# The end of the second attention and the start of the expert blocks: the last features' sum moved behind the list, sums over tiles in memory of their own, token numbers multiplied by ScalarE, expert weights loaded per block

## The diff under test

- In the last step `add_features` is not done; it runs behind the last operation of the list. The store of that last base is issued later, and the scatters, not the gathers, wait for it.
- In the step before the last, the attention state's sum after the last tile, which no later step reads, and its two matmuls are left out.
- `w2_early` lies below the attention's buffers, so that `e_w2` starts there and `in_tile`, `upto` and the others behind it lie elsewhere than before; the scan no longer waits for the last store of features.
- `hot_id` is made by ScalarE, tile by tile (32 operations of 128 x 39) with `tok_id` as the scale, where VectorE did 4 operations of 128 x 312.
- W1 isn't kept in SBUF: each block's W1 is loaded from DRAM into one of 4 buffers (39 loads of 1 MB) once its expert is known, and ScalarE copies nothing. In the place of W1's early loads, half of W2 is loaded early and half after the last logits.

```diff
@@ -208,10 +208,13 @@
         hot_block = sb("hot_block", [P, 2, CT, NB1], f16, on=l1r)
         hot_id = sb("hot_id", [P, 2, CT, NB1], f16, on=l1r)
         l1r.close()
-        w1_now = sb("w1_now", [P, 2, K, F])
-        e_w1 = sb("e_w1", [P, E, K, F])
-
-
+        below_w1 = sb("below_w1", [P, 2 * K * F])
+        w1_now = sb("w1_now", [P, OB, K, F])
+
+
+        EARLY = 4
+        l1b = ExitStack()
+        w2_early = sb("w2_early", [P, EARLY, M, C], on=l1b)
         l1a = ExitStack()
         xa = sb("xa", [P, GT, C], on=l1a)
         aT = sb("aT", [P, K, GN], on=l1a)
@@ -230,10 +233,11 @@
         below = sb("below", [P, P], bf16, on=l1a)
         ones_b = sb("ones_b", [P, P], bf16, on=l1a)
         iota_row, iota_block = sb("iota_row", [P, P], f16, on=l1a), sb("iota_block", [P, NB1], on=l1a)
-        tok_id = sb("tok_id", [P, T], f16, on=l1a)
+        tok_id = sb("tok_id", [P, T], on=l1a)
         restart = prob
         feat_gb, featT = a_out, aT
         l1a.close()
+        l1b.close()
         e_w2 = sb("e_w2", [P, E, M, C])
 
 
@@ -284,7 +288,7 @@
         scattered = [sem(f"scattered{u}") for u in range(2)]
         turned, pT_made, hid_ready, hid_made, f_ready, yT_made, yt_ready, f_made = (
             sem("turned"), sem("pT_made"), sem("hid_ready"), sem("hid_made"), sem("f_ready"), sem("yT_made"), sem("yt_ready"), sem("f_made"))
-        ew1_in = sem("ew1_in")
+        w1_in = w_in + [sem(f"w1_in{a}") for a in range(2, OB)]
         x_back, a_in, keep_made = [sem(f"x_back{n}") for n in range(4)], sem("a_in"), sem("keep_made")
         l_row_step = sem("l_row_step")
         aT_ready, aT_made, mid_ready, mid_made, q2_ready, q2_made, v2_ready, v2_made, k2_ready, k2_made, kk_ready, kk_made = (
...
@@ -472,30 +490,52 @@
                 sp.wait_ge(scattered[u], F0_ROWS[u])
             x_again(3)
             sp.wait_ge(f_made, PV * VISITS)
-            for e in range(E):
-                sp.dma_start(e_w1[:, e], d['ew1'][:, e]).then_inc(ew1_in, 16)
+            for e in range(EARLY):
+                sp.dma_start(e_w2[:, e], d['ew2'][:, e]).then_inc(ew2_in, 16)
+
+            def store_base(g):
+                sp.wait_ge(fg_step, 2 * g)
+                sp.dma_start(out_v[:, bass.ds((g - 1) * GT, GT)], X[:, bass.ds((g - 1) * GT, GT)]).then_inc(base_stored, 16)
 
             def store_step(g, u=None):
                 if isinstance(g, int) and g == 0:
                     return
-                sp.wait_ge(fg_step, 2 * g)
-                sp.dma_start(out_v[:, bass.ds((g - 1) * GT, GT)], X[:, bass.ds((g - 1) * GT, GT)]).then_inc(base_stored, 16)
+                if not (isinstance(g, int) and g == G):
+                    store_base(g)
                 sp.wait_ge(xn_made, GT * (norms(g)[2] + 1))
                 sp.wait_ge(tanh_made, g)
                 sp.dma_start(feat_v[:, bass.ds((g - 1) * GT, GT)], feat_n[:]).then_inc(feat_stored, 16)
 
             steps(sp, store_step)
             sp.wait_ge(feat_stored, 16 * G)
-            sp.wait_ge(base_stored, 16 * G)
+            sp.wait_ge(base_stored, 16 * (G - 1))
 
             sp.dma_start(gamma_col[:], d['gamma']).then_inc(l1_small, 16)
             sp.dma_start(beta_col[:], d['beta']).then_inc(l1_small, 16)
             sp.dma_start(b1_cols[:], d['b1_1']).then_inc(l1_small, 16)
             sp.dma_start(o_b2[:], d['L1_ffn_b2'].rearrange("(a e) c -> a e c", a=1).to_broadcast([P, E, C])).then_inc(l1_small, 16)
             sp.wait_ge(logit_made, G)
-            for e in range(E):
+            for e in range(EARLY, E):
                 sp.dma_start(e_w2[:, e], d['ew2'][:, e]).then_inc(ew2_in, 16)
-            sp.wait_ge(ew1_in, 16 * E)
+            sp.wait_ge(s_step, SLOTS1)
+            def load_block(n, a, i):
+                if not (isinstance(n, int) and n < OB):
+                    sp.wait_ge(o_mid_ready, M // 2 * (n - OB + 1))
+                e = sp.value_load(expert_of[0:1, bass.ds(n, 1)], min_val=0, max_val=E - 1)
+                sp.dma_start(w1_now[:, a], d['ew1'][:, bass.ds(e, 1)].rearrange("p e k f -> p (e k) f")).then_inc(w1_in[a], 16)
+
+            for a in range(2):
+                load_block(a, a, 0)
+            store_base(G)
+            for a in range(2, OB):
+                load_block(a, a, 0)
+            with sp.Fori(1, NB1 // OB) as i:
+                for a in range(OB):
+                    load_block(OB * i + a, a, i)
+            for n in range(NB1 // OB * OB, NB1):
+                load_block(n, n % OB, n // OB)
+            for a in range(OB):
+                sp.wait_ge(w1_in[a], (16 * VISITS if a < 2 else 0) + 16 * ((NB1 + OB - 1 - a) // OB))
             for u in range(2):
                 sp.wait_ge(scattered[u], F0_ROWS[u] + 16 * ((NB1 + 1 - u) // 2))
 
...
@@ -664,7 +692,7 @@
             steps(pool, pool_step)
 
             pool.wait_ge(feat_stored, 16 * G)
-            pool.wait_ge(base_stored, 16 * G)
+            pool.wait_ge(base_stored, 16 * (G - 1))
             pool.wait_ge(s_step, SLOTS1 + 5)
 
             def gather1(n):
@@ -682,6 +710,7 @@
             for n in range(OB):
                 gather1(n)
             pool.wait_ge(s_step, SLOTS1 + 7)
+            pool.wait_ge(base_stored, 16 * G)
             for n in range(NB1):
                 if n + OB < NB1:
                     gather1(n + OB)
@@ -873,15 +902,14 @@
 
             steps(act, act_step)
 
-            def copy_w1(n, u):
-                e = act.value_load(expert_of[0:1, bass.ds(n, 1)], min_val=0, max_val=E - 1)
-                nc.scalar.activation(w1_now[:, u], e_w1[:, bass.ds(e, 1)].rearrange("p e k f -> p (e k) f"), ACT.Copy).then_inc(w1_copied, 1)
-
-            act.wait_ge(ew1_in, 16 * E)
-            act.wait_ge(s_step, SLOTS1)
-            act.wait_ge(pack_ready, T // CT)
-            for n in range(2):
-                copy_w1(n, n)
+            act.wait_ge(s_const, 7)
+            for c in range(T // CT):
+                act.wait_ge(block_hot, c + 1)
+                if c >= 2:
+                    act.wait_ge(pack_ready, c - 1)
+                for t in range(CT):
+                    at = c * CT + t
+                    nc.scalar.activation(hot_id[:, c % 2, t], hot_block[:, c % 2, t], ACT.Identity, scale=tok_id[:, at:at + 1]).then_inc(id_hot, 1)
 
             def act_block(n, u, pair):
                 act.wait_ge(o_b1_made, n + 1)
@@ -890,8 +918,6 @@
                         act.wait_ge(o_mid_ready, M // 2 * n + m // 2 + 1)
                     nc.scalar.activation(o_midT[:, u, m], bank[1 + m // 2][:, (m % 2) * P:(m % 2 + 1) * P], ACT.Relu,
                                          bias=o_b1[:, u, m:m + 1]).then_inc(o_midT_made, 1)
-                if not (isinstance(n, int) and n >= NB1 - 2):
-                    copy_w1(n + 2, u)
 
             blocks1(act, act_block)
 
@@ -1417,7 +1443,7 @@
                     sb_row = l1_row(h // GB, 3).rearrange("p b c -> p (b c)")
                     scaled_norm(tiles_of(h), feat_tiles, h // GB, 2, [sb_row] * GT, feat_tiles, n_x, 2 * g - 1, (fg_step, 2 * h))
 
-                def add_features():
+                def add_features(h=h):
                     nc.vector.tensor_tensor(feat_gb[:], feat[:], all_tiles(h, 4), ALU.mult).then_inc(fg_step, 1)
                     dve.wait_ge(fg_step, 2 * h + 1)
                     nc.vector.tensor_tensor(x_of(h), x_of(h), feat_gb[:], ALU.add).then_inc(fg_step, 1)
@@ -1432,7 +1458,7 @@
                     if isinstance(g, int) and g < 2:
                         dve.wait_ge(x_back[2 + g], 16)
                     ln_stats(tiles_of(g + 2), n_next)
-                if n_x is not None and not alone:
+                if n_x is not None and not alone and not last:
                     add_features()
                 if ahead:
                     v_done(g + 1, 1 - u)
@@ -1465,7 +1491,7 @@
                 if last:
                     feat_done()
                     logits_done()
-                    return
+                    return add_features
 
                 nc.vector.tensor_scalar(state[:, 0], state[:, 0], keep[:, bass.ds(g, 1)], None, ALU.mult).then_inc(state_made, 1)
                 for j in range(GT):
@@ -1473,9 +1499,10 @@
                     nc.vector.tensor_tensor(score[:, j % 2], bank[4][:, (j % 2) * P:(j % 2 + 1) * P], causal[:], ALU.mult).then_inc(sc_made, 1)
                     if j == 0 and not alone:
                         logits_done()
-                    dve.wait_ge(kvs_ready, GT * g + j + 1)
-                    dve.wait_ge(state_made, 5 * g + 1 + j)
-                    nc.vector.tensor_tensor(state[:, (j + 1) % 2], bank[5][:].rearrange("p (k c) -> p k c", k=K), state[:, j % 2], ALU.add).then_inc(state_made, 1)
+                    if not (alone and j == GT - 1):
+                        dve.wait_ge(kvs_ready, GT * g + j + 1)
+                        dve.wait_ge(state_made, 5 * g + 1 + j)
```

(47 more changed lines are left out.)

## The program it belongs to

```python
# layer 1, after its attention has been added to x
h = _layernorm(x) * (1 + cb) + sb                    # feats: 4096 tokens x 256
expert = argmax(h @ centroids.T, axis=1)             # one of 8 experts per token
alpha = sigmoid(sum(h * centroids[expert], -1))
# the chosen expert of each token (F = 1024)
hn = layernorm(h) * g[expert] + b[expert]
y = h + relu(hn @ W1[expert].T + b1[expert]) @ W2[expert].T + b2[expert]
out = alpha * y + (1 - alpha) * h
x = x + gb * out
```

## Where the time went without the edit

| what | before |
|---|---|
| time, median of 3 | 1400.27 us |
| profiled execution, its time / its span | 1400.47 us / 1398.5 us |
| TensorE busy over the span | 1280.5 us, 92% |
| TensorE busy, 1074 to 1090 us | 1.35 of 16 us, granted clock 0.50, DMA 321 GB/s (busy share 0.79) |
| TensorE busy, 1090 to 1102 us | 1.62 of 12 us, granted clock 0.50, DMA 422 GB/s (busy share 1.01) |
| TensorE busy, 1125 to 1390 us (blocks) | 261.47 of 265 us, granted clock 1.00, DMA 32 GB/s (busy share 0.21) |
| pieces of one block on the chain (turn, first layer, second layer) | 0.22 + 3.57 + 3.46 us |
| `hot_row` / `hot_block` / `hot_id` on the chain, for 8 tiles | 1.14 / 0.39 / 0.39 us |
| `state` sum of one tile on VectorE | 0.69 us, x4 in the stretch 1036 to 1125 us |
| load of W2 of one expert, 1024 KB, x8 together | 13.5 us to landing, median |
| load of layer 0's weights, 1024 KB each, one by one | 5.7 us to landing, median |
| gathers `o_in<-feat_dram`, x39 | 2.8 us to landing, median |

### One profiled run, no edit

One profiled execution on the slowest core, in us unless ns is written; L12 is line 12 of the kernel. 1 busy time (PEld: TensorE's weight loads), 2 busy tenths in 40 slices (PEclk: granted clock), 3 DMA queues, 4 the chain that ended last, 5 costly groups with the idle time before them and its releaser, 6 DMA issues.

```text
span 1398.5 us, 23866 instructions
## 1 busy us (share of the span) xinstructions
PE 1280.5 (92%) x7888; PEld 1065.3 (76%) x7889; DVE 842.4 (60%) x2529; ACT 660.9 (47%) x1374; POOL 401.1 (29%) x322
## 2 busy tenths in 40 slices
PE   7989889878999999999998999999972599999996
PEld 4557545668999999999994666666662599999995
DVE  5467387876887757656644277777668333333332
ACT  3322233237777977777762323222200355555552
POOL 1000000012665565555534011111000133333332
PEclk9999799988999999999999999999985699999998
DMA  7001300033544554454645300000003522122220
GB/s 252 0 0 61 124 1 1 31 97 119 137 129 102 136 134 102 131 136 117 171 88 182 133 31 21 25 31 30 31 16 119 232 35 38 32 33 34 36 35 7
DMA packets 79748, 110.91 MB, mean 79 GB/s; under 512 B 13153, under 2 KB 69073, under 8 KB 77489
## 3 DMA queue, kind: packets, MB, share of 16 engines
q1 hardware_dynamic: 58864, 83.44, 17.1%
q0 software_dynamic: 20800, 26.44, 11.3%
HBM read 80.29 MB, written 30.49 MB: 79 GB/s over the span
## 4 chain that ended last, share of the span: by engine, by line
PE 69%; issue 23%; DVE 4%; DMA 1%; ACT 1%; POOL 1%; POOLq 0%; DVEq 0%; SPq 0%; ACTq 0%
PE bank L1907 13%; PE bank L1854 13%; PE bank L2101 10%; PE bank L2124 10%; PE bank L1963 6%; PE bank L2056 2%; PE bank L1972 2%; PE bank L1979 2%; PE bank L1967 2%; PE bank L2060 2%; PE bank L1837 1%; PE bank L1845 1%; PE bank L2062 1%; PE bank L2023 1%; PE bank L2033 1%
## 5 line engine op out<-in xcount | busy, mean ns | idle before, releaser
L558 POOL TENSOR_TENSOR rstd<-var_eps,half 128x4 f32<-128x4 f32 x48 | 57.2, 1192 | 565.7 <-DVE var_eps L985 565.7
L621 POOL DMA_INDIRECT acc_dram<-y_out,put_tok x80 | 141.0, 1763 | 165.4 <-DVE y_out L1289 153.5
L1332 DVE TENSOR_TENSOR hid_lo<-hid,hid_hi 128x258 fp32r<-128x258 f32 (+1 forms) x256 | 109.2, 427 | 129.0 <-ACT hid L808 127.0
L804 ACT ACTIVATE hid_hi<-bank,b_now 128x258 fp32r<-128x258 f32 (+1 forms) x256 | 123.7, 483 | 89.8 <-PE bank L1907 86.7
L1907 PE MATMUL bank<-pT_hi,w_hi 128*128 128x256 f32 (+1 forms) x512 | 150.6, 294 | 3.8 <-DVE pT_lo L1261 2.3
L891 ACT ACTIVATE o_midT<-bank,o_b 128x128 f32<-128x128 f32 x312 | 85.2, 383 | 133.9 <-DVE o_b L1585 123.3
L2101 PE MATMUL bank<-oT,w_now 128*128 128x128 f32 x1248 | 147.9, 277 | 0.0
L1854 PE MATMUL bank<-hid_hi,w_hi 128*128 128x256 f32 (+1 forms) x512 | 147.2, 287 | 0.0
L1907 PE MATMUL bank<-pT_hi,w_lo 128*128 128x256 f32 (+1 forms) x512 | 145.8, 285 | 0.0
L1907 PE MATMUL bank<-pT_lo,w_hi 128*128 128x256 f32 (+1 forms) x512 | 145.4, 284 | 0.0
L2101 PEld LDWEIGHTS bank<-oT,w_now 128*128 128x128 f32 x1248 | 144.8, 194 | 0.1
(11 more groups left out here) (290 smaller groups left out, 2600.6 us busy)
## 6 DMA issues: line engine op xcount, KB each, us to landing
w_raw<-L_ffn_w_in SPq DMA_DIRECT2D x32, 1024.0 KB, 5.7
e_w<-ew_in SPq DMA_DIRECT2D x16, 1024.0 KB, 14.5
feat_dram<-feat_n SPq DMA_DIRECT2D x8, 514.0 KB, 3.5
norm_dram<-xn SPq DMA_DIRECT2D x8, 512.0 KB, 3.0
acc_dram<-X SPq DMA_DIRECT2D x8, 512.0 KB, 4.1
y_dram<-X SPq DMA_DIRECT2D x8, 512.0 KB, 3.0
X<-L_attn_x_in SPq DMA_DIRECT2D x1, 2048.0 KB, 17.2
X<-acc_dram SPq DMA_DIRECT2D x1, 2048.0 KB, 8.2
```

Of the source, the lines that this page charges most:

```text
L621: nc.gpsimd.indirect_dma_start(out=acc_dram, out_offset=rows_at(put_tok, q, j), in_=y_out[0:n, q % 2, j], in_offset=None, bounds_check=B * ...
L804: nc.scalar.activation(hid_hi[:, m, 0:n], bank[2 + m % 3][:, 0:n], ACT.Gelu, bias=b_now[:, v, m:m + 1]).then_inc(hid_hi_made, 1)
L1332: nc.vector.tensor_tensor(hid_lo[:, m, 0:n], hid[:, m % 4, 0:n], hid_hi[:, m, 0:n].bitcast(f32), ALU.subtract).then_inc(hid_lo_made, 1)
```

## A guess before measuring

Bound: VectorE's chain through logits, scan and one-hot products to the first gather, then 39 blocks TensorE bounds at 7.25 us each. Gains of 0.9, 1.8, 0.8, 0.3 and 0 total 3.8 us: 1396.5 us, range 1394.8 to 1398.8.

## On the chip

New time over old: 0.9973, so close to no change.

The changed kernel takes 1397.39 us (median of 7 runs, 1394.88 to 1399.82); the kernel before took 1401.65 us (median of 7 runs, 1399.92 to 1403.09). The ratio is 0.9973, 95% interval 0.9963 to 0.9983: 3.8 us less, with 2.4 to 5.2 in the interval.

A forecast was written before the change was run, and what follows sets the result against it.

The forecast's parts named there:

- Logits, 0.9 us: Last step: without add_features the logits still wait for TensorE's router matmuls, so the logit copy comes only 0.9 us earlier.
- Scan, 1.8 us: Scan behind the logits: without the wait for the features' store it starts 1.8 us earlier still.
- One-hot products, 0.8 us: One-hot stretch of 9.6 us: with hot_id on ScalarE its chain ends about 8.8 us in, 0.8 us gained.
- Gather, 0.3 us gained: First gather, 6.84 us with full DMA engines: as much in flight as before, so given only 0.3 us.
- State sum, 0: Attention state's sum left out: it lay under GpSimd's reciprocal root, so 0 gained.
- The way to slower: The 39 blocks: W1 stream holds TensorE, gathers or scatters by 0.2 us each, 8 us, 1404.5 us; slower given 0.06.
- The way to more: First gather: with a shorter queue ahead it lands in 5 us, and the kernel takes 1395 us.

## Looking back

### Why the prediction was right, and where its steps were not

The prediction was 1396.5 us, 3.8 us less than 1400.27, with a range from 1394.8 to 1398.8. Measured were 1397.39 us and a ratio of 0.9973: the size is right and the range holds it. Its sum stood on 0.9 us at the logits, 1.8 at the scan, 0.8 at the one-hot products and 0.3 at the gather.

**The main cause.** Block 0's first layer starts 2.39 us earlier, as the first gather is issued 3.08 us earlier (42.69 to 39.61 us from a mark in the step before the last), by three cuts in VectorE's chain. With the three put back together and the rest of the change kept, the first layer started at 51.47 us in place of 49.66, and the kernel took 1400.43 us, 0.9997 (0.9987 to 1.0007) of the kernel before. So these cuts together carry the gain: 1.81 of the 2.39 us in these traces. What stays, the W1 stream, the early half of W2 and the state sum left out, is worth nothing that the runs resolve: its first layer started 0.58 us earlier than before the change, 0.27 at the gather's issue and 0.31 in its landing, the interval allows up to 1.8 us, and the cause of the 0.58 isn't shown.

**Logits, 0.9 us: right.** The prediction said that of the 2.45 us of sums taken out of the last step only 0.9 count, since the logits then wait for TensorE's router matmuls. The logit copy moved by 0.90 us, with 1.56 us of idle on that wait in front of it. It is the only cut that costs the start of the first layer something when it alone is put back (0.97 us). Putting it back also moves the store of features, and with it the start of the late weight loads, by 0.9 us, and it brings the base store and two more W1 loads ahead of the gather; no run tells these apart.

**Scan, 1.8 us: right as a length, wrong as a term of a sum.** The scan starts 2.67 us earlier, 1.77 beyond the logits'. But with this wait alone put back the gather was issued 1.74 us later and the first layer started at 49.62 us, no later than 49.66. The prediction took it that what the list sheds arrives at TensorE. In between stands the gather, whose time isn't fixed: from issue to turn it took 7.31 us in the changed kernel, 5.72 with the wait back, 3.43 with the late W2 out of its way, and 6.98 before. An earlier issue meets more weights in flight: 5 MB of them start behind the store of features and don't move with the scan. How much of the queued loads was still to move at the gather's issue can be estimated from their sizes and the GB/s of the stretch up to there:

| kernel | estimated MB still to move | gather's issue to its turn |
|---|---|---|
| late half of W2 behind the gathers | about 0 | 3.43 us |
| one W1 load fewer ahead | 1.4 | 4.65 |
| scan's wait put back | 1.7 | 5.72 |
| token products on VectorE | 2.4 | 7.27 |
| changed | 2.5 | 7.31 |
| before | 3.6 | 6.98 |
| all three cuts put back | 4.1 | 6.67 |
| features' sum put back | 5.0 | 7.40 |

Up to 2.4 MB the gather takes longer with each MB; beyond that it stays at 6.7 to 7.4 us. So with the scan's wait put back the 1.74 us of waiting, in which an estimated 0.8 MB more drained, cost nothing: 1.59 us came back in the landing; with all three cuts put back the loads ahead of the gather were over 4 MB, the landing stayed near 7 us, and the later issue counted: of its 2.81 us, 0.64 came back in the landing and 0.36 behind the first turn, which leaves the 1.81.

**One-hot products, 0.8 us: half of it.** The stretch went from 9.58 to 9.17 us, 0.41. ScalarE took 0.22 us a tile (24 in 5.32 us), 1.77 for 8, where the estimate was 0.2 and 1.7, and ScalarE started its second group only 2.6 us after its first, behind VectorE's work on the experts' numbers. With the products alone back on VectorE the gather was issued 0.39 us later, but the first layer started at the same 49.66 us, since a pause of VectorE behind the first turn (0.29 us, told below) was not there.

**Gather, 0.3 us gained: wrong sign.** It went from 6.84 to 7.17 us. The reason given was that as much is in flight as before. By the estimate above it was less, 2.5 MB for 3.6, and the landing was no shorter. Why it is 0.33 us longer is open. GpSimd's own instruction for it took 0.40 us longer, but with the features' sum put back that instruction was as short as before the change and the landing took 7.27 us.

**State sum, 0: right.** In the step before the last, VectorE's wait for GpSimd's reciprocal root grew from 0.40 to 0.99 us, and the normalized features started 1.28 us behind the `score` product both before and after.

**What the sum didn't have.** From the first turn to the first layer 0.36 us more were lost. It is the pause of 0.29 us that VectorE makes ahead of its work on the turned features. It is there in four of the eight kernels (the changed one, features' sum back, late W2 moved, one W1 load moved) and not in the other four (before, scan's wait back, products back on VectorE, all three back); its cause is open. On the other side the first layer took 5.40 us for 5.70; the granted clock between 1104 and 1106 us was 0.50 before and 0.75 after.

Added up as measured: 0.90 + 1.77 + 0.41 make the 3.08 us at the gather's issue; less 0.33 for its landing and 0.36 behind the turn, plus 0.30 of the clock, that is 2.69 us, the whole of the stretch. The 3.8 us of the ratio have 2.4 at the near end of their interval, so 2.7 and noise are enough for them. Nothing ahead of the stretch is seen to gain: the mark lies at 1050.08 us before the change and between 1047.95 and 1051.62 in the seven others, which all load W1 by block and half of W2 early. The prediction's 3.8 was reached with terms that were 0.4 and 0.6 us too good, and its agreement with the ratio is partly luck.

**The way to slower** (the W1 stream holds the blocks by 0.2 us each) didn't come: the 39 blocks take 281.37 us from the end of block 0's first layer to the last scatter's issue, before and after, with DMA traffic up from 32 to 159 GB/s and the gathers' median landing from 2.8 to 6.1 us. Gathers and loads are issued three or four blocks ahead, so nothing waits for them.

**The way to more** (the gather lands in 5 us with a shorter queue, 1395 us) was tried with 1 MB less ahead of it: the first gather was turned 4.65 us after its issue, and nothing came of it, since the second landed 7.5 us after its own and TensorE turns both blocks before the first layer. With all four late W2 loads held back until both gathers had landed, the first layer did start 3.9 us earlier, but W2 then came too late, TensorE idled for 8.36 us, and the kernel took 1404.34 us.

On a gather in full DMA engines, the Trainium skill, DMA: Bandwidth & Descriptors, section Queues, rings and completion order, says that an engine takes turns between the queues it has work for, a packet at a time. The traces agree so far as they show it: with the features' sum back in the last step, all four first W1 loads (4 MB) were issued 3 us and more before the gather, the engines were full until about 1104 us (busy share 1.04 from 1102 to 1104, 0.42 in the next two us), and the gather's turn was at 1097.7 us, 7.4 after its issue; it didn't stand behind them all.

### What to carry to other kernels

A cut in a chain that ends in a DMA is worth what is left when that DMA lands: ask what else is in flight then, and whether that moves with the cut. Where several cuts act ahead of such a point, undoing one alone can show nothing although together they carry the gain (here 0, 0 and 0.97 us alone, 1.81 together, at the start of the first layer and in one trace each); test them together too. And ahead of shortening one landing, look which one TensorE's program order asks for next.

### What the runs showed of the hardware that was not expected

GpSimd's first gather instruction took 1.08 us in the three kernels in which VectorE was idle beside it (before, features' sum back, all three back) and 1.48 or 1.49 in the five in which VectorE's two 128 x 1024 fp32 products and sums ran there; the gathers behind it took 0.94 to 0.97 in all. The next two rows are from the kernel with all three cuts put back:

```profile
1090.37 1.08 POOL L701 DMA_INDIRECT o_in<-feat_dram,slot_from  x1 [21.94 <-DVE slot_to L1592]
1091.76 0.96 POOL L701 DMA_INDIRECT o_in<-feat_dram,slot_from  x1 [0.31 <-issue]
```

Of the five, one differs from a kernel of the three only by where the sum stands: with the features' sum alone put back, 1.48 us became 1.08. The 0.40 us are about what the landing lost from before to after (6.84 to 7.17), but they don't explain it, as the landing took 7.27 us with the short instruction. The Trainium skill, SBUF — State Buffer, section Who interferes with whom, says that a `tensor_tensor` with both inputs in SBUF holds off GpSimd's reads; the 0.40 us are in keeping with it, though no run here shows that it is the reads that are held.

Block 0's first layer, 32 matmuls with the same inputs in shape and type, took 4.78, 5.21, 5.25, 5.27, 5.40, 5.70 and 5.99 us in the seven kernels in which TensorE had all of W2 in time. It begins at a granted clock of 0.50 (1.2 GHz) and ends at 1.00 (2.4 GHz), and the rise comes at another place in it each time. In the fastest it began at 1100.48 us, and the clock was 0.78 from 1102 to 1104; in the slowest it began at 1099.42, and the clock was still 0.50 from 1102 to 1104 and 0.91 in the next two us. A difference of less than a us there isn't to be put down to a change in the kernel.
